# Placing all but seven fix tiles ahead of the last main steps in a GNN layer with layer norm

## The chip, the cores and the metric

The kernel is one program on one core of a Trainium2 chip. The metric is the device time of one execution in microseconds, median of several runs. All times below are microseconds, unless marked ns.

## What is computed

There are 50,000 nodes with 256 float32 features and 12,500 edges with a source, a destination (sorted) and one of eight relations.

```python
hx = jnp.einsum('ni,rio->rno', x, weight)      # 8 relation weights 256x256
msg = hx[edge_type, src]
agg = jax.ops.segment_sum(msg, dst, num_segments=num_nodes)
node_repr = agg * 0.5 ** 0.5 + h_bias + (x @ loop_weight) * 0.5 ** 0.5
out = _layernorm(x + node_repr, axis=-1)
```

The destinations are drawn as 50000 u² with uniform u, and sorted: the low nodes have most of the edges.

## The kernel before

The node rows are worked in 98 blocks of 512 rows, each as two main pairs m (196 in all) of 256 rows. A pair is loaded into `x_in` (SyncE), turned on TensorE into `xt_ps` (L1232), split into a high part (ScalarE, L1082) and a low part (VectorE, L855), multiplied on TensorE with a bias product ahead of it (L1256) and twelve products behind it (L1265) into one of a few PSUM banks `y_ps`. VectorE takes statistics (L862, L876), ScalarE a root, VectorE a reciprocal (L893), and ScalarE scales from the bank into `y_out` (L1113). SyncE stores a block (L472). A bank is free when that scaling is done; beside the fix tiles (which have two banks) main products have four.

The edges are worked in 53 message pairs g of up to 256 edges, sorted by relation: GpSimd gathers source rows (L604), TensorE multiplies with the relation's weight, ScalarE moves the product, GpSimd scatters it (L611) into the table `message_rows` in HBM, in the order of the destinations. Rows of `out` with edges are stored without normalisation (`no_edge` masks the variance), and are completed later, in 99 fix tiles f of 127 edges each:

- SyncE loads the window `message_in` of tile f+6 in step f (L521), and every eight tiles a unit of `ranks` (L517, 256 KB), broadcast to all partitions.
- VectorE builds the compare mask `same` (`same_ranks`, L904), three tiles ahead of use.
- TensorE multiplies mask and window (`fix`, L1290), which adds up the messages of one destination. ScalarE carries row 0 over into the next window (`carry`, L1136), so tile f+1 can't start ahead of tile f's product.
- GpSimd gathers the stored rows of `out` into `y_fix` (`gather_fix`, L628), a ring of 16 tiles, in groups n of four tiles. VectorE adds the product (`add_rows`, L911), which needs the whole group gathered, and takes statistics (L916, L921); ScalarE (L1141), VectorE (L928, L933) and ScalarE (`fix_norm`, L1147) normalise the group, and GpSimd scatters it into `out` (`scatter_fix`, L633).

Every engine runs its own instruction list in order, written by one loop over the same list of steps, `slots` (made by `schedule`). A step holds a message pair, a main pair or neither, and at most one fix tile. Main pair 195 is step 248. The fix tiles begin at step 152; 88 of them lie in the 97 steps 152 to 248, with nine steps without one, about every eleventh. Six empty steps follow (`STORE_LATE`: a block's store is issued six steps behind its last pair), and then the last 11 tiles (`TAIL`), at steps 255 to 265. Within a step each engine does the parts of several earlier steps: VectorE sums tile f in its own step, takes its statistics one step later, the group's aggregate one step behind the group's last tile, reciprocals three steps behind; ScalarE normalises two tiles three steps behind and two four steps behind the group's last tile, which for the first norm is two steps behind the first step of the next group.

A gather of old rows must not see a block that isn't stored. `blocks_for(i)` bounds the rows of an early tile, and its gather waits for that many blocks (`wait_stored`). Before, tiles from `EARLY` = 92 on wait for all 98 blocks. `early_bound` holds the same bounds for VectorE's check of the sorted list, which would open a repair (not run with these inputs). GpSimd's list for the fix tiles is: gather group n+2, scatter group n, for n = 0 to 24. At its end it waits for the last scatters' landing and drains with the end of the block.

## Time and profile before

| | us |
|---|---|
| median of 3 runs | 691.85 (690.63 to 693.29) |
| the profiled execution | 690.3 |
| its span, first to last instruction | 688.6 |
| start of step 151, first with a fix tile after the change | 369.7 |
| last main product done (P) | 641.1 |
| last store issued | 645.7 |
| last scatter issued | 677.3 |
| GpSimd's last drain | 679.9, 8.4 long |

Shares of the span that the engines are busy: TensorE 87%, VectorE 75%, ScalarE 64%, GpSimd 62%. Such a share is an average over stages. A row of the timeline gives an instruction's start and duration, and in brackets how long its engine had been idle and what ended that. For an indirect DMA of GpSimd the row is the issue on the engine, not the transfer.

### The profile page before, as it was taken

The page shows a single profiled execution, that of the slowest core. Times are in us where ns is not written, and L with a number is a line of the kernel's source. Part 1 is how long each engine was busy: PE and PEld are TensorE (multiplying, and loading weights), DVE is VectorE, ACT ScalarE, POOL GpSimd, SP SyncE. Part 2 cuts the span into 40 slices and gives each one's busy share as a digit, 9 for nine tenths or more (in the row PEclk, how much of TensorE's full clock was granted, in tenths as well). Part 3 has the DMA queues.
Part 4 walks back from the last instruction along what each step waited for, and adds up shares of the span by engine and source line. Part 5 has one row for each costly group of instructions (what it writes and reads, how often), then busy time and mean ns, then how long its engine had stood idle before and what let it go on. Part 6 is the DMA issues. An engine that isn't in the chain of part 4 may idle for free. (4 is left out here: it accounts for less than half of the span.)

```text
span 688.6 us, 15464 instructions
## 1 busy us (share of the span) xinstructions
PE 599.7 (87%) x4505; PEld 550.5 (80%) x4505; DVE 519.4 (75%) x1808; ACT 438.5 (64%) x1048; POOL 424.2 (62%) x426
## 2 busy tenths in 40 slices
PE   2998997989999999899999999999999999899440
PEld 1887997888999998899999888787888888787310
DVE  6897756667676666767568998998999989899650
ACT  2444434576777676576666777777777787787640
POOL 1007877777777777777470275666676766666573
PEclk9999998999999999999999999999999999999755
DMA  7447575898798987988678899999999999997621
GB/s 259 150 127 230 199 237 183 294 324 290 267 322 297 312 290 263 296 298 260 225 243 279 269 270 300 296 296 316 314 311 329 318 294 326 324 300 245 196 94 40
DMA packets 70368, 180.42 MB, mean 262 GB/s; under 512 B 12990, under 2 KB 28800, under 8 KB 70287
## 3 DMA queue, kind: packets, MB, share of 16 engines
q1 hardware_dynamic: 50159, 131.75, 58.6%
q0 software_dynamic: 19584, 47.23, 21.0%
q8 instruction: 41, 0.67, 0.4%
q10 hardware_dynamic: 544, 0.44, 0.2%
q14 instruction: 40, 0.33, 0.1%
HBM read 102.23 MB, written 83.47 MB: 270 GB/s over the span
## 5 line engine op out<-in xcount | busy, mean ns | idle before, releaser
L855 DVE TENSOR_TENSOR xt_low<-xt_ps,xt_high 128x512 fp32r<-128x512 f32 x229 | 157.2, 687 | 120.2 <-ACT xt_high L1082 115.8
L1265 PE MATMUL y_ps<-w_low,xt_high 128*128 128x256 f32 x704 | 229.4, 326 | 0.0
L1265 PE MATMUL y_ps<-w_high,xt_high 128*128 128x256 f32 x704 | 199.6, 283 | 0.0
L1265 PE MATMUL y_ps<-w_high,xt_low 128*128 128x256 f32 x704 | 199.1, 283 | 0.0
L1082 ACT ACTIVATE xt_high<-xt_ps 128x512 fp32r<-128x512 f32 x229 | 137.2, 600 | 76.9 <-PE xt_ps L1232 76.7
L1113 ACT ACTIVATE y_out<-y_ps,rstd 128x256 f32<-128x256 f32 x352 | 146.9, 471 | 56.5 <-DVE rstd L893 56.4
L604 POOL DMA_INDIRECT gathered<-in_x,src_at x105 | 114.0, 1086 | 81.1 <-issue 79.0
L633 POOL DMA_INDIRECT out_rows<-y_fix,fix_at x99 | 99.0, 1000 | 96.4 <-ACT y_fix L1147 76.2
L1265 PEld LDWEIGHTS y_ps<-w_low,xt_high 128*128 128x128 f32 x704 | 134.6, 191 | 5.4
L1232 PE MATMUL xt_ps<-ident,x_in 128*128 128x128 f32 (+1 forms) x784 | 119.9, 276 | 20.8 <-DMA x_in<-in_x 6.1
L1265 PEld LDWEIGHTS y_ps<-w_high,xt_low 128*128 128x128 f32 x704 | 134.6, 191 | 3.3
L1265 PEld LDWEIGHTS y_ps<-w_high,xt_high 128*128 128x128 f32 x704 | 134.3, 191 | 0.0
L611 POOL DMA_INDIRECT message_rows<-message_out,edge_at x105 | 107.5, 1023 | 40.6 <-issue 30.3
L862 DVE BATCH_NORM_STATS2 stats<-y_ps 128x6 f32<-128x256 f32 x352 | 130.9, 414 | 0.0
L628 POOL DMA_INDIRECT y_fix<-out_rows,fix_at x99 | 100.6, 1016 | 34.9 <-issue 34.0
L1232 PEld LDWEIGHTS xt_ps<-ident,x_in 128*128 128x128 f32 (+1 forms) x784 | 91.0, 142 | 24.8 <-issue 19.0
L1256 PE MATMUL y_ps<-bias_rows,ones_h 128*128 128x512 bf16 x196 | 75.6, 385 | 21.3 <-ACT y_out L1113 21.0
L1290 PE MATMUL y_ps<-message_in,same 128*128 128x256 f32 x198 | 65.6, 415 | 15.2 <-ACT message_in L1136 12.5
L1265 PE MATMUL y_ps<-w_rel_low,xt_high 128*128 x212 | 64.2, 303 | 0.0
L1265 PE MATMUL y_ps<-w_rel_high,xt_high 128*128 x212 | 59.9, 283 | 0.0
L1265 PE MATMUL y_ps<-w_rel_high,xt_low 128*128 x212 | 59.8, 282 | 0.0
L1147 ACT ACTIVATE y_fix<-y_fix,fix_shift,fix_rstd 128x256 f32<-128x256 f32 x99 | 53.6, 592 | 9.3 <-DVE fix_shift L933 9.3
(171 smaller groups left out, 792.5 us busy)
## 6 DMA issues: line engine op xcount, KB each, us to landing
x_in<-in_x SPq DMA_DIRECT2D x97, 512.0 KB, 5.0
out_rows<-y_out SPq DMA_DIRECT2D x97, 512.0 KB, 5.6
message_in<-message_rows SPq DMA_DIRECT2D x99, 128.0 KB, 5.4
block_space<-out_rows SPq DMA_DIRECT2D x10, 512.0 KB, 6.6
out_rows<-block_space SPq DMA_DIRECT2D x10, 512.0 KB, 4.3
ranks<-rank_table SPq DMA_DIRECT2D x12, 256.0 KB
w_rel<-in_L_gnn_weight SPq DMA_DIRECT2D x1, 2048.0 KB, 13.3
gathered<-in_x,src_at POOLq DMA_INDIRECT x105, 4.4
```

Source lines behind the costliest of these rows:

```text
L604: nc.gpsimd.indirect_dma_start(gathered[:, c % (2 * ROWS_RING), :], None, x, bass.IndirectOffsetOnAxis(ap=src_at[:, c:c + 1], axis=0), bou ...
L611: nc.gpsimd.indirect_dma_start(message_rows, bass.IndirectOffsetOnAxis(ap=edge_at[:, c:c + 1], axis=0), message_out[:, c % (2 * OUT_RING), ...
L628: nc.gpsimd.indirect_dma_start(y_fix[:, i % FIX_RING, :], None, out[0:rows, :], bass.IndirectOffsetOnAxis(ap=fix_at[:, i:i + 1], axis=0), ...
L633: nc.gpsimd.indirect_dma_start(out, bass.IndirectOffsetOnAxis(ap=fix_at[:, i:i + 1], axis=0), y_fix[:, i % FIX_RING, :], None, bounds_chec ...
L855: nc.vector.tensor_tensor(xt_low[:, q % XT_RING, :], xt_ps[q % 2][:, :], xt_high[:, q % XT_RING, :].bitcast(F32), ALU.subtract).then_inc(l ...
L862: last = nc.vector.bn_stats(stats[:, ln_slot(b), 2 * (m % 2) + t, :], product_tile(m_at[m], t))
L1082: nc.scalar.activation(to, xt_ps[q % 2][:, :], ACT.Copy).then_inc(copied, 1)
L1113: last = nc.scalar.activation(y_tile(m, t), product_tile(m_at[m], t), ACT.Copy, scale=rstd[:, ln_slot(b), i:i + 1])
L1232: last = nc.tensor.transpose(xt_ps[q % 2][:, at_column:at_column + parts], rows[t][:, k * P:(k + 1) * P], ident[0:parts, 0:parts])
L1256: nc.tensor.matmul(y_ps[bank[q]][:, :], ones_h[:, :], bias_rows[:, :], start=True, stop=False)
L1265: return nc.tensor.matmul(to, xt[:, at_row:at_row + P], w, start=start, stop=stop)
L1290: nc.tensor.matmul(f_tile(i), same[:, i % WINDOW_RING, :], message_in[:, i % WINDOW_RING, :], start=True, stop=True).then_inc(f_product, 1)
```

## The change

It moves work and adds little: two small selects at the start, for the bounds, and a `drain` on GpSimd.

- `schedule` spreads the fix tiles over the steps up to six ahead of the last main step (`PLAIN_END`), and keeps seven for the tail. Tiles 0 to 91 lie in steps 151 to 242, one in each; steps 243 to 248 hold only main pairs; tiles 92 to 98 lie in steps 255 to 261.
- Gathers: tiles 0 to 87 have stepped bounds, 88 to 91 wait for 88 blocks, 92 to 95 for 95, and 96 to 98 for all 98 (`LACKS_BEFORE`, `LACKS_LAST`, `STEPPED`).
- GpSimd's order at the end: the gathers of groups 23 and 24 stand behind the scatters of groups 21 and 22, no longer ahead.
- The compares of tiles 0 to 31 are made at steps 48 to 79, among the message pairs, and are kept in `w_rel`, which is free then; four rank units are loaded there too, each with a wait for eight compares.
- The last compares (tiles 95 to 98) are built ahead of the first tail tile's sum.
- `nc.gpsimd.drain()` stands behind the last scatter, ahead of the waits for its landing.

```diff
-TAIL = 11
-LAST = 7
+TAIL = 7
+LAST = 3
+PLAIN_END = 6
+LACKS_BEFORE = 10
+LACKS_LAST = 3
+MADE_EARLY = 32
...
-        until = (m + 1 - first) * (fixes - TAIL) // rest
+        until = min(fixes - TAIL, (m + 1 - first) * (fixes - TAIL) // (rest - PLAIN_END))
...
+    STEPPED = EARLY - 8
...
+        MASKS_AT = LISTS_AT + 16
...
+                for u in range(MADE_EARLY // UNIT):
+                    if s == MASKS_AT + (u + 1) * UNIT:
+                        sp.wait_ge(same_built, (u + 1) * UNIT)
+                        load_ranks(u + 2)
...
-                blocks = blocks_for(i) if i < EARLY else BLOCKS
+                blocks = blocks_for(i) if i < STEPPED else BLOCKS - LACKS_BEFORE if i < STEPPED + 4 else BLOCKS - LACKS_LAST if i < EARLY else BLOCKS
...
+            def gather_group(n):
+                for i in group_tiles(n):
+                    if i == 4 * n and n >= 4:
+                        pool.wait_ge(fix_scattered[(n - 4) % 4], fix_gathers(n - 4))
+                    gather_fix(i)
+
             for n in range(FGROUPS):
-                for i in group_tiles(n + 2):
-                    if i == 4 * (n + 2) and n >= 2:
-                        pool.wait_ge(fix_scattered[(n - 2) % 4], fix_gathers(n - 2))
-                    gather_fix(i)
+                if n < FGROUPS - 4:
+                    gather_group(n + 2)
                 for i in group_tiles(n):
                     pool.wait_ge(f_normed, i + 1)
                     scatter_fix(i)
+                if FGROUPS - 4 <= n < FGROUPS - 2:
+                    gather_group(n + 2)
             pool.wait_ge(flag_ready, 1)
             flag = pool.value_load(repair_flag[0:1, 0:1], min_val=0, max_val=1 << 20)
+            nc.gpsimd.drain()
...
-                if s == f_at[0] - 3:
-                    for i in range(3):
+                if s == MASKS_AT:
+                    dve.wait_ge(rel_split, 8)
+                if 0 <= s - MASKS_AT < MADE_EARLY:
+                    same_ranks(s - MASKS_AT)
+                for f in fs:
+                    if MADE_EARLY <= f + 3 < FT - TAIL + 3:
+                        same_ranks(f + 3)
+                if s == f_at[FT - TAIL]:
+                    for i in range(FT - TAIL + 3, FT):
                         same_ranks(i)
```

GpSimd at the end of the fix tiles. `stored0` to `stored3` are the semaphores of the four block buffers, `f_normed` counts normalised tiles, and x4 stands for four of the same. Before, from the gathers of tiles 88 to 91 on (second row):

```order
L633 DMA out_rows<-y_fix,fix_at 50000x256 [waits f_normed] x4
L628 DMA y_fix<-out_rows,fix_at 128x256 [waits stored3,stored2,fix_scattered2]
L628 DMA y_fix<-out_rows,fix_at 128x256 x3
L633 DMA out_rows<-y_fix,fix_at 50000x256 [waits f_normed] x4
L628 DMA y_fix<-out_rows,fix_at 128x256 [waits stored2,stored1,stored3,stored0,fix_scattered3]
L628 DMA y_fix<-out_rows,fix_at 128x256 x3
L633 DMA out_rows<-y_fix,fix_at 50000x256 [waits f_normed] x4
L628 DMA y_fix<-out_rows,fix_at 128x256 [waits fix_scattered0]
L628 DMA y_fix<-out_rows,fix_at 128x256 x2
L633 DMA out_rows<-y_fix,fix_at 50000x256 [waits f_normed] x11
```

And now, again from the gathers of tiles 88 to 91 on (second row):

```order
L652 DMA out_rows<-y_fix,fix_at 50000x256 [waits f_normed] x4
L647 DMA y_fix<-out_rows,fix_at 128x256 [waits stored2,stored3,stored1,fix_scattered2]
L647 DMA y_fix<-out_rows,fix_at 128x256 x3
L652 DMA out_rows<-y_fix,fix_at 50000x256 [waits f_normed] x8
L647 DMA y_fix<-out_rows,fix_at 128x256 [waits stored2,stored1,stored3,stored0,fix_scattered3]
L647 DMA y_fix<-out_rows,fix_at 128x256 x3
L652 DMA out_rows<-y_fix,fix_at 50000x256 [waits f_normed] x4
L647 DMA y_fix<-out_rows,fix_at 128x256 [waits stored1,stored3,stored0,fix_scattered0]
L647 DMA y_fix<-out_rows,fix_at 128x256 x2
L652 DMA out_rows<-y_fix,fix_at 50000x256 [waits f_normed] x7
```

Before, the gathers that want all four buffers' stores stand ahead of 15 scatters; now the scatters of tiles 80 to 87 go ahead of the gathers of 92 to 95, four more scatters ahead of the gathers of 96 to 98, and seven behind them.

VectorE in the loop, from the statistics of the first group to the step of fix tile 5. Before, each step's sum (`y_fix<-y_fix,raw_scale,y_ps`) is followed by a compare (`same<-ranks,row_rank`):

```order
L911 SCALAR_TENSOR_TENSOR y_fix<-y_fix,raw_scale,y_ps 128x256 [waits carried,f_product,fix_gathered1]
L904 TENSOR_SCALAR same<-ranks,row_rank 128x128
L855 TENSOR_TENSOR xt_low<-xt_ps,xt_high 128x512 [waits copied]
L862 BN_STATS stats<-y_ps 128x6 [waits product,moments]
L862 BN_STATS stats<-y_ps 128x6
L876 BN_AGGR mean_var<-stats 128x2 [waits stats_done]
L876 BN_AGGR mean_var<-stats 128x2 x3
L879 TENSOR_TENSOR masked<-mean_var,no_edge 128x4 [waits moments]
L916 BN_STATS fix_stats<-y_fix 128x6 [waits f_summed]
L911 SCALAR_TENSOR_TENSOR y_fix<-y_fix,raw_scale,y_ps 128x256 [waits carried,f_product,fix_gathered1]
L904 TENSOR_SCALAR same<-ranks,row_rank 128x128 [waits f_product,ranks_loaded1]
```

And now in the same part of the program:

```order
L948 BN_AGGR fix_mean_var<-fix_stats 128x2 x3
L938 SCALAR_TENSOR_TENSOR y_fix<-y_fix,raw_scale,y_ps 128x256 [waits carried,f_product,fix_gathered1]
L881 TENSOR_TENSOR xt_low<-xt_ps,xt_high 128x512 [waits copied]
L919 RECIPROCAL rstd<-std 128x4 [waits normed,std_ready]
L888 BN_STATS stats<-y_ps 128x6 [waits product,moments]
L888 BN_STATS stats<-y_ps 128x6
L943 BN_STATS fix_stats<-y_fix 128x6 [waits f_summed]
L938 SCALAR_TENSOR_TENSOR y_fix<-y_fix,raw_scale,y_ps 128x256 [waits carried,f_product,fix_gathered1]
L881 TENSOR_TENSOR xt_low<-xt_ps,xt_high 128x512 [waits copied]
```

The compares are gone from these steps, up to tile 28's; nothing else changed its order on VectorE there.

## Rows read from the trace of the kernel before

**Rows 1.** The page: span and number of instructions.

```profile
span 688.6 us, 15464 instructions
```

**Rows 2.** Waits, 380 to 640 us: us in total, times, longest.

```profile
PEld y_ps L1256 <- ACT y_out L1113: 38.5, 51, 1.8
```

**Rows 3.** Stretches: length; busy PE, PEld, DVE, ACT, POOL; clock, DMA share, GB/s.

```profile
372.20:390.10 17.90, 17.80 (x135) 16.34 (x133) 16.73 (x64) 12.33 (x34) 0.00 (x0) 1.00 0.89 271
508.90:530.40 21.50, 20.27 (x151) 18.39 (x151) 20.39 (x83) 16.85 (x45) 13.55 (x15) 1.00 0.98 326
532.90:555.30 22.40, 21.07 (x153) 18.55 (x152) 20.34 (x82) 17.03 (x45) 14.12 (x14) 1.00 0.96 312
```

**Rows 4.** Timeline of TensorE: start, us, engine, line, operation [idle before].

```profile
352.11 0.38 PE L1256 MATMUL y_ps<-bias_rows,ones_h 128*128 128x512 bf16 x1
...
354.19 0.38 PE L1256 MATMUL y_ps<-bias_rows,ones_h 128*128 128x512 bf16 x1
...
369.68 0.39 PE L1256 MATMUL y_ps<-bias_rows,ones_h 128*128 128x512 bf16 x1 [0.77 <-ACT y_out L1113]
...
641.08 0.60 PE L1290 MATMUL y_ps<-message_in,same 128*128 128x256 f32 x2
```

**Rows 5.** Timeline of ScalarE, GpSimd and VectorE, three fix groups in the loop.

```profile
552.67 1.09 ACT L1147 ACTIVATE y_fix<-y_fix,fix_shift,fix_rstd 128x256 f32<-128x256 f32 x2
...
554.10 1.03 POOL L633 DMA_INDIRECT out_rows<-y_fix,fix_at  x1 [3.90 <-ACT y_fix L1147]
...
559.33 1.05 POOL L628 DMA_INDIRECT y_fix<-out_rows,fix_at  x1 [0.31 <-issue]
...
563.63 1.00 POOL L628 DMA_INDIRECT y_fix<-out_rows,fix_at  x1 [0.30 <-issue]
...
572.77 0.45 DVE L911 SCALAR_TENSOR_TENSOR y_fix<-y_fix,raw_scale,y_ps 128x256 f32<-128x256 f32 x1
```

**Rows 6.** Timeline of SyncE's queue, GpSimd, VectorE and ScalarE in the tail.

```profile
633.40 0.34 SPq L472 DMA_DIRECT2D out_rows<-y_out  x1
...
645.72 0.34 SPq L472 DMA_DIRECT2D out_rows<-y_out  x1
...
649.88 1.04 POOL L628 DMA_INDIRECT y_fix<-out_rows,fix_at  x1 [4.73 <-issue]
...
663.06 1.00 POOL L628 DMA_INDIRECT y_fix<-out_rows,fix_at  x1 [0.30 <-issue]
...
665.70 0.48 DVE L911 SCALAR_TENSOR_TENSOR y_fix<-y_fix,raw_scale,y_ps 128x256 f32<-128x256 f32 x1 [2.86 <-DMA y_fix<-out_rows,fix_at]
...
667.34 1.09 ACT L1147 ACTIVATE y_fix<-y_fix,fix_shift,fix_rstd 128x256 f32<-128x256 f32 x2 [2.21 <-DVE fix_shift L933]
...
677.27 0.98 POOL L633 DMA_INDIRECT out_rows<-y_fix,fix_at  x1 [0.30 <-issue]
```

**Rows 7.** Timeline of TensorE, two neighbouring fix products in the tail.

```profile
650.05 1.19 PE L1290 MATMUL y_ps<-message_in,same 128*128 128x256 f32 x2 [0.72 <-ACT message_in L1136]
651.96 0.77 PE L1290 MATMUL y_ps<-message_in,same 128*128 128x256 f32 x1 [0.72 <-ACT message_in L1136]
```

**Rows 8.** By line: operation xcount, ns min/median/max, first and last start us.

```profile
L1397 POOLq DRAIN  x1: 189/189/189, 0.4 to 0.4; - x1
...
L166 POOLq DRAIN  x1: 8399/8399/8399, 679.9 to 679.9; - x1
...
L672 POOLq EVENT_SEMAPHORE  x3: 42/43/6387, 673.2 to 679.7; - x3
```

**Rows 9.** DMA issues, 400 to 640 us and then 640 to 689: KB, us to landing.

```profile
message_in<-message_rows SPq DMA_DIRECT2D x76, 128.0 KB, 5.8
...
message_in<-message_rows SPq DMA_DIRECT2D x5, 128.0 KB, 2.0
```

**Rows 10.** The compare's line, and TensorE's waits from 140 to 220 us.

```profile
L904 DVE TENSOR_SCALAR same<-ranks,row_rank x99: 275/281/489, 367.4 to 661.8; 128x128 f32<-128x128 f16 x99
...
PE xt_ps L1232 <- DVE xt_low L855: 3.9, 4, 1.4
```

More of the change, by code:

```diff
@@ L158, in gnn_layernorm_kernel @@
     EARLY = (FT - LAST) // 4 * 4
-    EARLY_STEP = BROWS * (blocks_for(EARLY - 1) - blocks_for(AHEAD - 1)) // (EARLY - AHEAD)
-    EARLY_ROW = min(BROWS * blocks_for(i) - EARLY_STEP * i for i in range(EARLY))
+    STEPPED = EARLY - 8
+    EARLY_STEP = BROWS * (blocks_for(STEPPED - 1) - blocks_for(AHEAD - 1)) // (STEPPED - AHEAD)
+    EARLY_ROW = min(BROWS * blocks_for(i) - EARLY_STEP * i for i in range(STEPPED))
     message_rows = nc.dram_tensor("message_rows", (MROWS, D), F32).ap()
@@ L443, in f_tile, with same_tile @@
             return y_ps[4 + i % 2][:, 0:D]
+        def same_tile(i):
+            return w_rel[:, i * P:(i + 1) * P] if i < MADE_EARLY else same[:, i % WINDOW_RING, :]
         def at_slot(s):
@@ L556, in _ @@
                         load_window(f + 6)
-                    if f % UNIT == UNIT - 1 and f // UNIT + 2 < UNITS:
+                    if f >= MADE_EARLY and f % UNIT == UNIT - 1 and f // UNIT + 2 < UNITS:
                         sp.wait_ge(same_built, f + 1)
@@ L597, in _ @@
             pool.wait_ge(bound_made, 2)
+            nc.gpsimd.affine_select(out=early_bound[:, :], in_=early_bound[:, :], compare_op=ALU.is_gt, fill=float(BROWS * (BLOCKS - LACKS_BEFORE)), base=STEPPED,
+                                    pattern=[[0, 1]], channel_multiplier=-1).then_inc(bound_made, 1)
+            pool.wait_ge(bound_made, 3)
+            nc.gpsimd.affine_select(out=early_bound[:, :], in_=early_bound[:, :], compare_op=ALU.is_gt, fill=float(BROWS * (BLOCKS - LACKS_LAST)), base=STEPPED + 4,
+                                    pattern=[[0, 1]], channel_multiplier=-1).then_inc(bound_made, 1)
+            pool.wait_ge(bound_made, 4)
             nc.gpsimd.affine_select(out=early_bound[:, :], in_=early_bound[:, :], compare_op=ALU.is_gt, fill=float(SKIP), base=EARLY,
@@ L902, in same_ranks @@
                     dve.wait_ge(ranks_loaded[(i // UNIT) % 2], 16 * (i // UNIT // 2 + 1))
-                wait(dve, f_product, i - WINDOW_RING + 1)
-                nc.vector.tensor_scalar(same[:, i % WINDOW_RING, :], ranks[:, (i // UNIT) % 2, i % UNIT, :], row_rank[:, i:i + 1], None, ALU.is_equal).then_inc(same_built, 1)
+                if i >= MADE_EARLY:
+                    wait(dve, f_product, i - WINDOW_RING + 1)
+                nc.vector.tensor_scalar(same_tile(i), ranks[:, (i // UNIT) % 2, i % UNIT, :], row_rank[:, i:i + 1], None, ALU.is_equal).then_inc(same_built, 1)
             def add_rows(i):
@@ L950, in prepare_lists @@
                     dve.wait_ge(keys_ready, 1)
-                    dve.wait_ge(bound_made, 3)
+                    dve.wait_ge(bound_made, 5)
                     link(nc.vector.tensor_tensor(key_eq[0:FTP, :], key_f[0:FTP, :], next_f[0:FTP, :], ALU.is_gt))
@@ L1003, in _ @@
                 for f in fs:
-                    add_rows(f)
-                if s == f_at[0] - 3:
-                    for i in range(3):
+                    if f < FT - TAIL:
+                        add_rows(f)
+                if s == MASKS_AT:
[7 more added lines that the diff above has]
+                    for i in range(FT - TAIL + 3, FT):
                         same_ranks(i)
                 for f in fs:
-                    if f + 3 < FT:
-                        same_ranks(f + 3)
+                    if f >= FT - TAIL:
+                        add_rows(f)
                 if s in late_at:
@@ L1289, in fix @@
                 wait(pe, f_summed, i - 1)
-                nc.tensor.matmul(f_tile(i), same[:, i % WINDOW_RING, :], message_in[:, i % WINDOW_RING, :], start=True, stop=True).then_inc(f_product, 1)
+                nc.tensor.matmul(f_tile(i), same_tile(i), message_in[:, i % WINDOW_RING, :], start=True, stop=True).then_inc(f_product, 1)
             def flag_group(k):
```

## The prediction, made before the change was run

> **What bounds the kernel now.** I read the tail first, since most of the change is there, then the loop of main steps with fix tiles, then the drain. A step is one row of the kernel's step list; P is the moment at which TensorE has finished the last main product and takes the next fix tile, 641.1 us [rows 4].
>
> *The end.* The chain that ends last holds only GpSimd scatters, so I followed GpSimd back through its timeline. It stands idle 4.7 us and resumes at 649.88, which is P+8.8, because its gather of tiles 92 to 95 wants the last block stored; that store was issued at 645.72 [rows 6]. From there 22 indirect DMAs (7 gathers, 15 scatters) follow each other at 1.29 us, up to 677.27+0.98 = 678.25, P+37.1 [rows 6]. The fix tiles themselves take 1.91 us a piece there, at half clock (the products of two neighbours start at 650.05 and 651.96) [rows 7], and are not what the end waits for. Then come the landing of the last scatter, at which GpSimd's waits end (679.7), and one drain of 8.40 us [rows 8]. The span ends at 688.6 [rows 1].
>
> *The loop.* From 369.68 to P it takes 271.4 us [rows 4] for steps 151 to 248. TensorE stands idle mostly for a PSUM bank that ScalarE's norm frees, 38.5 us in the loop by the weight loads' row [rows 2]. A plain step takes 2.08 us (352.11 to 354.19) [rows 4], a step with a fix tile 17.9/7 = 2.56 while GpSimd is still, and later 21.5/8 = 2.69 where the groups of four tiles end together with a block, 22.4/8 = 2.80 where they end a step beside one [rows 3]. DMA share is 0.96 to 0.98 in the last two stretches, GpSimd is at it nearly throughout, VectorE is 91 to 95% busy [rows 3]. So four resources are close to each other.
>
> **The change part by part.**
>
> *The tail order (a gain).* Before, all 22 DMAs come behind the last store. Now 92 to 95 wait for block 94 only, and behind the last store there are 3 gathers and 7 scatters. Block 94's store was issued at 633.40, P-7.7 [rows 6]; with plain steps of 2.1 behind it I put it at P-6.3. A store takes 649.88-645.72 = 4.2 us until GpSimd moves on [rows 6], so gathers 92 to 95 run from P-2.1 to P+3.2, scatters 88 to 91 (normalised by then) to P+8.4, and gathers 96 to 98 from P+8.5, just when the last store has landed (P+8.8 before, some 0.5 less now that VectorE and ScalarE have no fix work beside the last block). They end at P+12.4. The first scatter of 92 to 95 stands behind VectorE's sums of tiles 96 and 97: from the end of the last gather (663.06+1.00) to the norm's start (667.34) it was 3.3 us [rows 6], and 0.7 more for the norm and the release. Scatters from P+16.4, seven of them, 6 times 1.285 and 0.98: P+25.1. Gain 37.1-25.1 = **12.0 us**. Cover: the fix chain from P+4.5 in steps of 1.91 has tile 98's product by P+16, its scatter is due at P+24. If block 94's store slips 2 us the gain is 10; it can't be over 12.5, because the last store holds the last three gathers. Range 8 to 12.5.
>
> *Fix tiles denser in the loop (a gain from phase, a loss by density).* Before, 88 tiles lie in 97 steps, and a plain step every eleven shifts the groups against the blocks. Now 92 lie in a row (151 to 242) and every group ends with a block, followed by six plain steps. If nothing new came late, a step would take 2.69. What comes late is GpSimd: scatters of group n, then gathers of group n+3. From the end of a group's first norm (552.67 and half of the 1.09 of two) to the end of the gathers three groups on (563.63+1.00) it is 11.4 us [rows 5]. Then L, the landing. The rows bound L: at least 665.70-664.06 = 1.6 us in the quiet tail, where VectorE waited for it [rows 6]; at most 572.77-564.63 = 8.1, where it did not wait [rows 5]. The nearest load under the same traffic is the message window: 5.8 us from issue to landing in the loop against 2.0 in the tail [rows 9]; 3.8 more than 1.6 gives L = 5.4, which I take. By the code a group's first norm comes two steps behind the first sum of the next group, so eight steps must hold 2 steps + 11.4 + L. With 5.6+11.4+5.4 = 22.4 us that is 2.80 a step, over 2.69. VectorE will wait some 0.4 us per group for its gathers.
>
> In the Trainium skill, "Perfetto Trace Analysis", section "DMA Instruction — SWDGE (GPSIMD)", the end of such a row is the end of descriptor generation and not of the transfer. By that rule L has to be added to every gather's row; the 1.6 us above agree.
>
> *The compares leave the loop.* The first 32 of 99 compares (0.28 us each [rows 10]) move to steps 48 to 79, their four rank loads too. VectorE gets 9 us back in steps 151 to 182, so these can go at 2.56 until the same loop of gathers binds (from the fourth group): (5.4+11.4+5.4)/8 = 2.78. Where they go to, TensorE waited for VectorE 3.9 us in four waits within 80 us [rows 10]; 32 times 0.28 = 9.0 us is the upper bound of the cost, 0 the lower. Most of it stands beside idle VectorE time, so I take **+0.7**. SyncE's wait for the eighth compare holds block loads that are four blocks ahead; nothing.
>
> Loop: 12 steps of 2.56, 19 of 2.78, 61 of 2.80, 5 plain of 2.1 and the last product 1.6: 30.7+52.8+170.8+10.5+1.6 = 266.4 against 271.4. Gain **5.0**, with L = 6.0 it is none.
>
> *The drain.* It now starts when the engine has finished its last scatter, not 1.7 us later after the landing (678.25 to 679.9 [rows 6, 8]). The end of the program drains once more. A GpSimd with nothing behind it drained in 0.19 us at the start [rows 8]; the other bound is 8.40 again. I take 0.2, with another 0.2 for the waits behind: gain 1.7-0.4 = **1.3**. Nearest is 0.19, as nothing is issued between the two.
>
> *Two more selects on GpSimd* at the start stand in its long wait for the lists: nothing.
>
> Sum on the profiled execution, 690.3: -12.0-5.0-1.3+0.7 = 672.7. It is 1.5 below the median of the runs (691.85); I add half of that: **673.5**.
>
> **The rivals.**
>
> *A: gathers land in time.* L at 4.5 or less: steps of 2.63 (GpSimd's own eight DMAs take 10.5 us per group) and then 2.69: 81.5+164.1+12.1 = 257.7, gain 13.7, time 664 to 665. For it: the two stretches at 2.69. Against it: each held only about two groups before a plain step gave slack back. In the Trainium skill, "DMA: Bandwidth & Descriptors", section "Where 436 GB/s comes from", HBM allows about 358 GB/s per core, over the 326 of the aligned stretch; by that rule the loop would have room and this rival would be the likelier. But the share of 0.98 speaks against that.
>
> *B: density eats it up.* L = 6.0 to 6.3: step 2.88 to 2.91, loop within a few us of before; 678 to 682.
>
> *C: the second drain costs 8.4 again.* Then the time is 8.2 more than forecast, 681 to 682. For: the one late drain that is seen stands behind hundreds of indirect DMAs, and nothing tells what it does in its 8.4 us. Against: nothing stands between the two.
>
> *D: slower than before.* The loop of scatter, gather, landing and sum feeds itself: later gathers push sums, norms, scatters. The rest gains 12.6 us, so the loop must reach 284 us, 3.01 a step in 80 steps; that is from L = 7.1. At L = 7.9 a step is 3.11, the time 699. Against: the load that I took L from has 5.8 as its median, and slower steps mean fewer bytes per us.
>
> **How the numbers follow.** Forecast 0.51, A 0.22, B 0.12, C 0.11, D 0.04. A measurement of this kernel can tell about 0.5% (3.5 us) from no change. A, B, C and the forecast are all faster by more; two of B and C together can come near: faster 0.93, same 0.03, slower 0.04. The range goes from A to B and C: 663 to 684.
>
> **What would show it.** The last scatter ends 25 us behind the last main product, GpSimd resumes with three gathers at about P+8.5; a new wait of VectorE's sum for the gather, up to 0.5 us per group in the loop; steps of 2.8; the compares of 32 tiles before 220 us without longer steps; a GpSimd drain of 8.4 us that starts with the last scatter's end, and a short one. I am wrong if steps 183 to 242 take 2.7 (A) or over 2.95 (D), if the last drain is long again (C), or if gathers 96 to 98 start later than P+11.

## The result and the profile after

| | before | after |
|---|---|---|
| median of 5 runs, us | 691.50 (690.63 to 693.29) | 686.08 (685.17 to 687.65) |
| the profiled execution, us | 690.3 | 687.5 |
| its span | 688.6 | 685.8 |

The ratio is 0.9925, with a 95% interval of 0.9902 to 0.9948: 5.4 us faster, where 18 were forecast, and outside the range of 663 to 684. The tail and the drain came out as forecast. Nearly the whole miss is in the loop. Of all executions below one ran in a slower state, of copyfirst (696.14 us, granted clock 0.953), and it is left out of that kernel's median and ratio.

The page of the changed kernel answers to [rows 1]:

```profile
span 685.8 us, 15466 instructions
```

The timeline of TensorE (start, duration, operation, idle before) answers to [rows 4]. A row L1291 is the bias product that opens a main pair; the last row is the first fix product behind the last main product, so it marks P:

```profile
372.45 0.39 PE L1291 MATMUL y_ps<-bias_rows,ones_h 128*128 128x512 bf16 x1
...
387.63 0.39 PE L1291 MATMUL y_ps<-bias_rows,ones_h 128*128 128x512 bf16 x1
...
399.06 0.39 PE L1291 MATMUL y_ps<-bias_rows,ones_h 128*128 128x512 bf16 x1 [0.46 <-ACT y_out L1148]
...
458.75 0.38 PE L1291 MATMUL y_ps<-bias_rows,ones_h 128*128 128x512 bf16 x1
...
503.02 0.39 PE L1291 MATMUL y_ps<-bias_rows,ones_h 128*128 128x512 bf16 x1 [0.65 <-ACT y_out L1148]
505.54 0.38 PE L1291 MATMUL y_ps<-bias_rows,ones_h 128*128 128x512 bf16 x1
508.38 0.39 PE L1291 MATMUL y_ps<-bias_rows,ones_h 128*128 128x512 bf16 x1 [0.16 <-ACT y_out L1148]
510.92 0.38 PE L1291 MATMUL y_ps<-bias_rows,ones_h 128*128 128x512 bf16 x1
514.72 0.39 PE L1291 MATMUL y_ps<-bias_rows,ones_h 128*128 128x512 bf16 x1 [0.66 <-ACT y_out L1148]
...
637.07 0.39 PE L1291 MATMUL y_ps<-bias_rows,ones_h 128*128 128x512 bf16 x1 [0.59 <-ACT y_out L1148]
...
651.48 0.60 PE L1325 MATMUL y_ps<-message_in,same 128*128 128x256 f32 x2
```

Step 151 starts at 372.45, 2.8 us later than before (369.68 [rows 4]). From there to P it takes 279.0 us against 271.4, so the loop lost 7.6 us where a gain of 5.0 was forecast. And it became regular: 503.02 to 514.72 is one group of four steps, 11.70 us, in the pattern 2.52, 2.84, 2.54, 3.80, and the same four lengths return, to 0.02 us, until the fix tiles end. In steps without a compare a group takes 11.43 us (387.63 to 399.06).

GpSimd's timeline in the tail answers to [rows 6], with the sum that waits for the last gathers:

```profile
647.60 1.04 POOL L647 DMA_INDIRECT y_fix<-out_rows,fix_at  x1 [7.03 <-DMA out_rows<-y_out]
...
659.41 1.04 POOL L647 DMA_INDIRECT y_fix<-out_rows,fix_at  x1 [1.53 <-DMA out_rows<-y_out]
...
662.08 1.00 POOL L647 DMA_INDIRECT y_fix<-out_rows,fix_at  x1 [0.31 <-issue]
664.73 0.48 DVE L938 SCALAR_TENSOR_TENSOR y_fix<-y_fix,raw_scale,y_ps 128x256 f32<-128x256 f32 x1 [2.01 <-DMA y_fix<-out_rows,fix_at]
...
675.60 0.98 POOL L652 DMA_INDIRECT out_rows<-y_fix,fix_at  x1 [0.31 <-issue]
```

Seen from P = 651.48, gathers 92 to 95 start at P-3.9, gathers 96 to 98 at P+7.9, and seven scatters end the list at 675.60+0.98 = 676.58, P+25.1. Before it was P+37.1. The drains, by line (ns, start), answer to [rows 8]:

```profile
L694 POOLq DRAIN  x1: 12816/12816/12816, 672.2 to 672.2; - x1
...
L171 POOLq DRAIN  x1: 41/41/41, 685.5 to 685.5; - x1
```

The record of the new drain starts while scatters are still queued, so its end is what counts: 672.2+12.8 = 685.0, 8.4 us behind the last scatter. The program's own drain behind it takes 0.04 us. From the last scatter's end to the end of the span it is 685.75-676.58 = 9.2 us; before it was 688.58-678.25 = 10.3.

On the two profiled executions: start of step 151 +2.8, loop +7.6, tail -12.0, end -1.2, together -2.8 us (688.6 to 685.8). The medians are 5.4 apart, so the two executions don't show all of it.

The waits from 380 to 640 us (us in total, times, longest) answer to [rows 2]:

```profile
PEld y_ps L1291 <- ACT y_out L1148: 33.2, 45, 1.1
...
DVE xt_low L881 <- ACT xt_high L1117: 24.3, 44, 1.0
...
ACT y_fix L1182 <- DVE fix_shift L960: 14.4, 22, 0.7
```

Two things are to be read here. No row has VectorE's sum waiting for a gather, which was the mechanism of the forecast. And the counts are multiples of the 22 or so groups: the fix norm waits for the shift 22 times, once in each group, the split (`xt_low`) for the copy (`xt_high`) 44 times, twice in each. Before, the first of these was 6.7 us in 10 waits and the second 19.8 in 31. Waits that come once or twice in every group hint at a chain that closes on itself.

### The profile page after: what moved, and what is told of

It is laid out like the page before. It is cut to its first block, busy times and chain, and to the rows that moved or that the text cites. A ratio compares the mean times of both kernels' runs of the same rounds, so it can differ in the third digit from the quotient of the medians.

```text
span 685.8 us, 15466 instructions
## 1 busy us (share of the span) xinstructions
PE 600.8 (88%) x4505; PEld 549.9 (80%) x4505; DVE 519.0 (76%) x1808; ACT 437.2 (64%) x1048; POOL 423.8 (62%) x428
## 4 chain that ended last, share of the span: by engine, by line
DVE 31%; PE 27%; issue 18%; ACT 17%; DMA 3%; POOL 1%; POOLq 0%; DVEq 0%; ACTq 0%
PE y_ps L1300 18%; DVE stats L888 10%; ACT xt_high L1117 6%; PE xt_ps L1267 6%; DVE xt_low L881 5%; ACT y_out L1148 4%; ACT y_fix L1182 3%; DVE mean_var L902 2%; DVE fix_stats L943 2%; PE y_ps L1291 2%; ACT message_out L1163 2%; DVE rstd L919 1%; DVE y_fix L938 1%; DMA work<-in_edge_type 1%; DVE fix_mean_var L948 1%
## 5 line engine op out<-in xcount | busy, mean ns | idle before, releaser
L623 POOL DMA_INDIRECT gathered<-in_x,src_at x105 | 112.0, 1067 | 79.8 <-issue 75.5
L1291 PE MATMUL y_ps<-bias_rows,ones_h 128*128 128x512 bf16 x196 | 75.4, 385 | 19.3 <-ACT y_out L1148 18.1
L1325 PE MATMUL y_ps<-message_in,same 128*128 128x256 f32 x134 | 44.7, 417 | 10.8 <-ACT message_in L1171 7.0
```

Source lines behind the costliest of these rows:

```text
L623: nc.gpsimd.indirect_dma_start(gathered[:, c % (2 * ROWS_RING), :], None, x, bass.IndirectOffsetOnAxis(ap=src_at[:, c:c + 1], axis=0), bou ...
L1291: nc.tensor.matmul(y_ps[bank[q]][:, :], ones_h[:, :], bias_rows[:, :], start=True, stop=False)
```

## The chain of one group

The chain of work, in order of time, in one period of the changed kernel (start, us, what; "issue" is time in which nothing that the profile shows is waited for):

```profile
521.52 0.04 DVE xt_low L881
521.56 0.57 issue
522.13 0.77 DVE stats L888 x2
...
527.56 0.17 DVE fix_rstd L955
527.73 0.65 DVE stats L888 x2
528.38 0.07 DVE fix_shift L960
...
528.49 0.48 issue
528.98 0.19 ACT y_fix L1182
...
529.47 0.57 ACT xt_high L1117
...
532.11 0.59 ACT y_fix L1182
532.70 0.49 ACT xt_high L1117
...
533.22 0.04 DVE xt_low L881
```

It starts at a split at 521.52 and is back at a split at 533.22, 11.70 us later, and no instruction of TensorE is in it. VectorE takes the statistics, makes the reciprocal and the shift of the fix group behind the main statistics of the same step; ScalarE waits for the shift, normalises fix tiles ahead of its copy of the next turned pair; VectorE's split waits for that copy, and the next statistics stand behind the split. "Issue" has 36.0% of this chain, but it is not idle time as a whole. In two of its longest pieces (0.57 us from 521.56, 0.48 us from 528.49) the engine is at work, by the timelines of VectorE and ScalarE:

```profile
521.52 0.69 DVE L881 TENSOR_TENSOR xt_low<-xt_ps,xt_high 128x512 fp32r<-128x512 f32 x1 [0.81 <-ACT xt_high L1117]
...
528.47 1.09 ACT L1182 ACTIVATE y_fix<-y_fix,fix_shift,fix_rstd 128x256 f32<-128x256 f32 x2 [0.67 <-DVE fix_shift L960]
```

So the chain is mostly work of two engines in turn, and each idles mainly where it waits for the other.

That is the theory that the experiments test (**the chain**). Its rivals: **the late gathers** (the forecast's own mechanism), **the traffic** (DMA share 0.98 in these steps), and **TensorE**, busiest by the first row below. VectorE is hardly less busy (42.29 of 46.80 us there, TensorE 42.61), but its load alone isn't the bound: phase and halfnorm give it the same instructions, and their loops are 7.0 and 9.4 us shorter.

## The experiments

The second column is the start, in the timeline of VectorE, of the split (`xt_low`) of step 153's main pair; "loop" is from there to the start of the split of step 248's pair, 95 steps. For the kernel before they are 370.15 and 635.65, for the changed one 372.91 and 646.41. The last scatter is the end of its issue on GpSimd. Ratios are to the kernel before, timed beside each. Its median was 691.50 beside the changed kernel, 688.74 beside phase, dmalight, shiftfirst and nomask, 689.98 beside copyfirst, spread, nodrain and drainmid, and 689.92 beside the other four. So medians of different series can differ by up to 3 us with no cause in the kernel; there the loop and the ratio are safer.

| kernel | split 153 | loop | last scatter | median us | ratio, 95% |
|---|---|---|---|---|---|
| before | 370.15 | 265.5 | 678.3 | 691.50 | 1 |
| after | 372.91 | 273.5 | 676.6 | 686.08 | 0.9925 (0.9902 to 0.9948) |
| phase | 372.90 | 266.5 | 670.3 | 679.19 | 0.9814 (0.9761 to 0.9867) |
| dmalight | 373.35 | 273.5 | 677.0 | 687.13 | 0.9956 (0.9925 to 0.9988) |
| shiftfirst | 373.25 | 271.4 | 675.0 | 686.25 | 0.9936 (0.9912 to 0.9960) |
| nomask | 369.67 | 275.2 | 675.0 | 686.68 | 0.9955 (0.9931 to 0.9979) |
| copyfirst | 372.61 | 274.1 | 677.6 | 688.48 | 0.9983 (0.9947 to 1.0019) |
| spread | 370.88 | 266.3 | 674.5 | 685.94 | 0.9944 (0.9922 to 0.9967) |
| nodrain | 369.94 | 273.5 | 673.5 | 688.84 | 0.9981 (0.9953 to 1.0009) |
| drainmid | 372.47 | 273.7 | 676.4 | 687.14 | 0.9975 (0.9949 to 1.0002) |
| halfnorm | 374.54 | 264.1 | 668.8 | 677.89 | 0.9823 (0.9806 to 0.9839) |
| halfprod | 372.50 | 273.2 | 675.9 | 685.68 | 0.9928 (0.9906 to 0.9950) |
| phaseshift | 371.55 | 263.8 | 665.9 | 676.92 | 0.9803 (0.9771 to 0.9835) |
| oldtail | 373.50 | 273.5 | 688.3 | 697.51 | 1.0103 (1.0084 to 1.0122) |

### What sets the dense step

**dmalight: less traffic.** Three quarters of each window's columns are not loaded.

```diff
-                sp.dma_start(message_in[:, i % WINDOW_RING, :], message_rows[i * RUN:i * RUN + P, :])...
+                sp.dma_start(message_in[:, i % WINDOW_RING, 0:64], message_rows[i * RUN:i * RUN + P, 0:64])...
```

> The changed kernel whose message windows are loaded with 64 of 256 columns, so the products of the fix tiles use old data in the other columns; 96 KB less per fix step, about an eighth of the bytes of a step. Theory traffic: with a DMA share of 0.98 in the loop the step shrinks, from 2.92 to 2.69 or less, and the kernel is 15 us or more faster. Theory ring: the step stays 2.92 within 0.03, the share falls to about 0.87 and the kernel is as fast as the changed one, within 2 us. Theory gathers: landing gets shorter, steps go to 2.7 to 2.8.

The stretch of four groups from 466.0 to 512.8 (length; busy PE, PEld, DVE, ACT, POOL; clock, DMA share, GB/s), in the changed kernel:

```profile
466.00:512.80 46.80, 42.61 (x307) 37.22 (x306) 42.29 (x169) 35.73 (x94) 32.19 (x33) 1.00 0.98 313
```

and in dmalight:

```profile
466.00:512.80 46.80, 42.36 (x301) 37.27 (x306) 42.27 (x171) 35.74 (x92) 32.20 (x33) 1.00 0.90 279
```

The traffic falls from 313 to 279 GB/s and the share from 0.98 to 0.90, and the loop takes 273.5 us as before. The traffic doesn't set the step. Rival A took the limit of 358 GB/s (the Trainium skill, "DMA: Bandwidth & Descriptors", section "Where 436 GB/s comes from") as a sign of room, and the forecast held the share of 0.98 against it. The 313 GB/s measured lie below the page's figure, and this run agrees with it as far as it goes: the share was high, and there was room. How near the limit was no run here shows.

**halfnorm: an instruction of the chain made shorter.** The norm of each fix tile covers 128 of 256 columns; the other half is left as it was.

```diff
                 y = y_fix[:, i % FIX_RING, :]
+                y = y_fix[:, i % FIX_RING, 0:P]
```

> The changed kernel with one edit: ScalarE normalises only 128 of the 256 columns of each fix tile (the other half of the fix sums is left as it was). Chain between VectorE and ScalarE: the four fix norms stand in the chain that repeats every four dense steps, each gets about 0.13 us shorter, so four steps fall from 11.69 to about 11.2 us (2.80 us a step), the loop ends some 8 to 10 us earlier, total 676 to 679 us. If TensorE, the traffic or the gathers set the step, it stays at 2.92 us and the total within 1.5 us of 686 us.

The norm's line in halfnorm (ns, min/median/max):

```profile
L1183 ACT ACTIVATE y_fix<-y_fix,fix_shift,fix_rstd x99: 477/488/495, 391.3 to 661.8; 128x128 f32<-128x128 f32 x99
```

and in the changed kernel:

```profile
L1182 ACT ACTIVATE y_fix<-y_fix,fix_shift,fix_rstd x99: 584/596/602, 389.6 to 670.1; 128x256 f32<-128x256 f32 x99
```

A norm got 0.108 us shorter, 0.84 ns for each column left out; that is the 0.833 ns per element of the Trainium skill, "ScalarE: Activation LUTs", section "Step-by-step: what each stage is for". Four in a group make 0.43 us. Two splits of halfnorm that are four steps apart:

```profile
510.03 0.68 DVE L881 TENSOR_TENSOR xt_low<-xt_ps,xt_high 128x512 fp32r<-128x512 f32 x1
...
521.30 0.68 DVE L881 TENSOR_TENSOR xt_low<-xt_ps,xt_high 128x512 fp32r<-128x512 f32 x1
```

A group takes 521.30-510.03 = 11.27 us, against 11.70: 0.43 less, to the hundredth what the four norms saved. The groups without a compare show the same once more, 11.01 us against 11.43:

```profile
406.60 0.69 DVE L881 TENSOR_TENSOR xt_low<-xt_ps,xt_high 128x512 fp32r<-128x512 f32 x1 [0.80 <-ACT xt_high L1117]
...
417.61 0.69 DVE L881 TENSOR_TENSOR xt_low<-xt_ps,xt_high 128x512 fp32r<-128x512 f32 x1 [0.80 <-ACT xt_high L1117]
```

The loop is 9.4 us shorter, the median 8.2 us. ScalarE is idle a quarter of this stretch in the changed kernel (35.73 of 46.80 us busy), and yet each 0.1 us on it counted in full. It may not go on so: in halfnorm the chain that the profile follows from 521.3 to 533.0 us is TensorE's for 98%, so that at 11.27 us a way through TensorE is about as long.

**halfprod: the control on the busiest engine.** TensorE's fix product covers 128 of 256 columns; the other half of the sums is left out.

```diff
-                nc.tensor.matmul(f_tile(i), same_tile(i), message_in[:, i % WINDOW_RING, :], ...)
+                nc.tensor.matmul(f_tile(i)[:, 0:P], same_tile(i), message_in[:, i % WINDOW_RING, 0:P], ...)
```

> The changed kernel with one edit: TensorE's product for each fix tile computes 128 of its 256 columns (the other half of the fix sums is left out). It is the control to the run above: TensorE is the busiest engine of the dense steps, but the chain theory has no instruction of TensorE in the chain, so the step stays at 2.92 us within 0.02 and the total at 685 to 687 us. If TensorE sets the step, each dense step gets shorter by about 0.1 us for one saved half product, and the loop ends about 8 us earlier.

The same stretch in halfprod:

```profile
466.00:512.80 46.80, 39.31 (x299) 36.67 (x305) 42.26 (x169) 35.78 (x92) 32.16 (x33) 1.00 0.96 311
```

TensorE is busy 39.3 us in place of 42.6 (16 tiles, two instructions for each, and 0.1 us less for an instruction). The loop: 273.2 in place of 273.5. The busiest engine gave 3.3 us back in this stretch, and the step took nothing of it. The chain that the profile follows in halfprod runs in part through TensorE all the same (its main products have 15 to 30% in five stretches of 20 us between 440 and 620), at the same period of 11.70 us. So several ways through the engines are about equally long, and the view of one chain proves little by itself; the proof is in halfnorm and halfprod together.

**phase: the same tiles, one step later.** A group then ends a step beside a block's last pair and no longer with it. There are as many tiles and the same instructions; five plain steps are left at the end in place of six.

```diff
-        until = min(fixes - TAIL, (m + 1 - first) * (fixes - TAIL) // (rest - PLAIN_END))
+        until = min(fixes - TAIL, (m - first) * (fixes - TAIL) // (rest - PLAIN_END))
```

> The changed kernel with its 92 dense fix tiles one step later (152 to 243), so that every group of four ends one step beside a block's end; nothing else differs. In the changed kernel a dense step takes 2.86 without and 2.92 with a compare, and VectorE never waits for a gather. Theory ring: the step's length comes from a loop of waits between VectorE and ScalarE (group statistics, shift, norm, copy of the next turned pair, split), so it depends on how groups lie against blocks. Then the dense step changes, to 2.76 to 2.85, the value of the off-beat stretches before (22.4 us for eight), and the kernel is 5 to 10 us faster. Theory traffic: steps are as long as the bytes need; 2.92 stays and the time is that of the changed kernel within 1 us. Theory gathers (the one forecast): 2.92 stays too.

The loop falls from 273.5 to 266.5 us and the median by 6.9. Waits of this kernel, 380 to 640 us:

```profile
DVE xt_low L881 <- ACT xt_high L1117: 17.8, 24, 0.9
...
DVE y_fix L938 <- DMA y_fix<-out_rows,fix_at: 1.3, 2, 0.8
```

The fix norm's wait for the shift is gone (14.4 us in the changed kernel), and the split waits 24 times, not 44. Most groups with a compare now take 11.42 us in place of 11.70, and those without one 10.86 in place of 11.43.

**shiftfirst** and **phaseshift: the shift ahead of the main statistics**, alone and with the later phase.

```diff
                     fix_reciprocals(group_end[s - 3])
+                    fix_shifts(group_end[s - 3])
                 if kind_before == "m" and before >= HOLD:
                     take_stats(before)
-                if s - 3 in group_end:
-                    fix_shifts(group_end[s - 3])
```

> The changed kernel with VectorE's shift of a fix group directly behind the reciprocal it needs, ahead of the main pair's statistics and no longer behind them. Theory ring: ScalarE waits for that shift 0.65 us once in every group of the dense loop, and the chain of waits runs through it; with it 0.3 to 0.7 us earlier, four steps take 11.1 to 11.5 in place of 11.69, and the kernel is 4 to 12 us faster. Theories traffic and gathers: 2.92 a step stays, the time is that of the changed kernel.

> The kernel with each fix group placed one main step later, and with the fix tiles' shift (two small VectorE instructions) moved directly behind its reciprocal, ahead of the main statistics. If the chain between VectorE and ScalarE sets the dense step, the two small edits add up: dense steps of 2.72 to 2.87 us in place of 2.92, a total of 676 to 681 us. If the later phase alone is what counts, the same as with the phase alone, about 679 to 680 us. If the late gathers or the traffic set the step, it stays at 2.92 us and the total at about 686 us.

Alone it cuts the wait for the shift from 14.4 us to 2.3, but shortens the loop by 2.1 us only (to 271.4), and the median doesn't move; 4 to 12 us were expected. Groups take 11.65 us with a compare (11.70 in the changed kernel) and 11.20 without (11.43). The trace shows a way round the shift that is nearly as long: the chain of one period, 521.18 to 532.85 us, goes from VectorE's compare to TensorE's fix product, by ScalarE's scaling of `y_out` to the bias product and twelve main products (1.43 us), and back to VectorE. So the chain above is one of at least two, 0.05 us apart in the groups with a compare. With the later phase the loop is 263.8 us and the median 676.92, the best of all versions, 1.97% below the kernel before. Whether it is better than phase alone isn't settled; the intervals overlap.

**copyfirst: ScalarE's copy ahead of the fix norms.** This takes the norms out of the way of the copy, one step later.

```diff
                 copy_xt(s + 2)
+                for after in (4, 5):
+                    if s - after in group_end:
+                        for i in list(group_tiles(group_end[s - after]))[2 * (after - 4):2 * (after - 3)]:
+                            fix_norm(i)
...
-                    if s - after in group_end:
-                        for i in list(group_tiles(group_end[s - after]))[2 * (after - 3):2 * (after - 2)]:
-                            fix_norm(i)
```

> The changed kernel with ScalarE's norms of a fix tile behind the next step's copy of the turned pair, no longer ahead of it. In the dense loop ScalarE waits 0.65 us for VectorE's shift with that copy queued behind, and VectorE waits 0.56 us for the copy, twice in four steps. Theory ring: both waits go, four steps take 10.5 to 11.1 in place of 11.7, the loop is 12 us or more shorter and the total 670 to 676. If the ring closes by another way (norm of the main pairs behind the reciprocal), 2.85 to 2.92 stays and the total is that of the changed kernel within 3 us.

Nothing gained, where 12 us and more were expected. Its waits, 380 to 640 us, have a row that the changed kernel lacks:

```profile
DVE y_fix L938 <- DMA y_fix<-out_rows,fix_at: 19.5, 11, 3.3
```

With the norms a step later, scatters and gathers come a step later, and VectorE waits for gathers 11 times. By the splits of every fourth step about half of the groups take 10.4 to 10.7 us, as the chain theory wanted, and the others 11.5 to 14.7. So the mechanism of the forecast exists, about one step away: in the changed kernel it is covered.

### The early compares

**nomask**: all compares are made in the loop again.

```diff
-MADE_EARLY = 32
+MADE_EARLY = 0
...
+                if s == f_at[0] - 3:
+                    for i in range(3):
+                        same_ranks(i)
```

> The changed kernel without the early compares: all compares three tiles ahead in the loop, rank units loaded there, as before. If the early compares and their rank loads are what delays step 151 (372.4 against 369.7 before), it begins at 369.5 to 370.0 here. In steps 151 to 182 the ring then has the compare in it as in the later steps: 2.92 in place of 2.86, 1.5 to 2 us. Together within 1.5 us of the changed kernel, rather faster. If the delay had another cause, step 151 stays at 372.

The loop takes 1.7 us more and step 153 comes 3.2 us earlier; the medians differ by 0.6 us. The expectation, 1.5 to 2 us in the loop for the compares, came. What the compares cost among the message pairs isn't settled: nodrain and halfnorm have the same instructions as the changed kernel up to there, and reach the split of step 153's pair at 369.9 and 374.5 us, so one profile can't tell 3 us. In sum, moving them is worth nothing that can be measured.

### The tail and the plain steps at its start

**oldtail**: the changed kernel with the old places and the old bound (98 blocks) for the gathers of tiles 92 to 98.

```diff
-... BLOCKS - LACKS_LAST if i < EARLY else BLOCKS
+... BLOCKS
...
-                if n < FGROUPS - 4:
+                if n < FGROUPS - 2:
...
-                if FGROUPS - 4 <= n < FGROUPS - 2:
-                    gather_group(n + 2)
```

> The changed kernel with the order of the last seven fix tiles as before the change: tiles 92 to 98 are gathered in the old places and wait for all 98 blocks. It prices the tail alone. By the prediction's sum for the tail, the last scatter ends about 36 to 37 us behind the last main product in place of 25.1 us, so the total is about 697 us, 11 to 12 us slower than the changed kernel. If the tail's gain came from the fuller loop rather than from the order of these seven tiles, the total stays within 3 us of 686 us.

The loop is the same to 0.1 us and all of the difference stands in the tail: the last scatter ends at 688.3 in place of 676.6, the median is 11.4 us higher, and the kernel is slower than the one before. GpSimd waits for the last store, and then has all the rest to do:

```profile
659.93 1.04 POOL L647 DMA_INDIRECT y_fix<-out_rows,fix_at  x1 [30.45 <-DMA out_rows<-y_out]
```

So the tail's order carries the change; without it the denser loop alone would be a loss.

**spread**: no plain steps; the 92 tiles lie up to the last main step.

```diff
-PLAIN_END = 6
+PLAIN_END = 0
```

> The changed kernel with its 92 fix tiles spread over all 97 main steps again (five steps without one between them, none at the end), seven tiles in the tail, the tail order, the early compares and the drain kept. Theory ring: the plain steps change the groups' place against the blocks and let the chain between VectorE and ScalarE fall behind and catch up; a step is 2.75 to 2.83 as before, the loop takes 267 to 272 us against 273.5 of the changed kernel (and 265.5 of the kernel before), and the total is 3 to 7 us under the changed one. If instead each fix tile in the loop simply costs its share (92 against 88), the step is 2.85 and the total equals the changed one within 1 us.

The loop takes 266.3 us, 7.2 less: steps without a fix tile stand among the others again, and the groups shift against the blocks. But the last scatter ends 37.2 us behind the split of step 248's pair in place of 30.2, as the fix tiles reach up to the last step: behind P GpSimd still issues 21 indirect DMAs, against 15 in the changed kernel. The two cancel, and the 3 to 7 us that were expected of the whole kernel didn't come.

### The drain

**nodrain** takes the new drain away; **drainmid** adds one at the first fix group, long before the end.

```diff
-            nc.gpsimd.drain()
```

```diff
+                if n == 0:
+                    nc.gpsimd.drain()
```

> The changed kernel without the added drain. From the last scatter's end to the end of the span it was 10.3 us before and 9.2 in the changed kernel. If the drain's place is what gave that, it is 10.3 here and the total is 1.2 us above the changed kernel; if the last section is shorter for another reason, it stays at 9.2.

> The changed kernel with one more drain on GpSimd ahead of the first fix scatter, where the engine has nothing to do for 25 us, behind 222 of the 408 indirect DMAs. Theory fixed: a drain behind indirect DMAs takes 8.4 us each time; then the late one is 8.4 again behind the last scatter and nothing changes, as the new one is hidden. Theory backlog: a drain works off what the DMAs since the last drain left; then the new one takes 4 to 5 us in the idle stretch and the late one is about 4 us in place of 8.4, and the kernel is 4 us faster.

In nodrain the program's own drain is long again, and from the last scatter's end to the end it is 10.3 us in place of 9.2 (by line, ns, start):

```profile
L171 POOLq DRAIN  x1: 8399/8399/8399, 675.2 to 675.2; - x1
```

These 1.2 us are read from profiles. The medians can't show them: nodrain's is 2.8 us over the changed kernel's, but from another series, and drainmid, which has the new drain, stands between the two at 687.14.

In drainmid the record of the drain in the middle lasts 9.7 us, beside GpSimd's idle time. As at the end, it starts while DMAs ahead of it are still queued, here the last four gathers:

```profile
L688 POOLq DRAIN  x1: 9738/9738/9738, 360.0 to 360.0; - x1
...
364.24 1.00 POOL L647 DMA_INDIRECT y_fix<-out_rows,fix_at  x1 [0.30 <-issue]
```

It ends at 360.0+9.74 = 369.74, 4.5 us behind the last gather's end (365.24). The one behind the last scatter still ends 8.1 us behind it (684.5 less 676.4), against 8.4 in the changed kernel. Neither theory fits both numbers: a fixed price of 8.4 us fails in the middle, and a backlog would have made the late drain about 4 us. An early drain saves at most 0.3 us of the late one; what the length of a drain depends on stays open.

## Why the prediction was wrong

**The tail: right, and to the tenth by luck.** Forecast P+25.1, measured P+25.1; three gathers at P+8.5, measured P+7.9. Tiles 92 to 95 were gathered 1.8 us earlier than forecast. The last gathers ended 0.8 us earlier than forecast (663.08 = P+11.6 for P+12.4), and from there to the first of the seven scatters (667.80) it took 4.7 us for 4.0: VectorE and ScalarE took the 3.3 us that were forecast up to the norm's start (666.37), but the norm and the release 1.4 in place of 0.7. The two cancel. oldtail confirms the price: 11.4 us by the medians for 12.0 forecast.

**The drain: right.** Gain forecast 1.3, measured 1.2 on two profiled executions. Rival C didn't come.

**Before step 151: unsettled.** Forecast +0.7, profile +2.8, of which one profile can't tell 3.

**The loop: wrong, by 12.6 us, and this decides the case.** By the bias rows above, in the forecast's own terms:

| steps | forecast | measured | from |
|---|---|---|---|
| the first 31 | 83.5 | 86.3 | 372.45 to 458.75 |
| the next 61 | 170.8 | 178.3 | 458.75 to 637.07 |
| plain steps and last product | 12.1 | 14.4 | 637.07 to 651.48 |
| sum | 266.4 | 279.0 | |

The step that failed is the sentence "If nothing new came late, a step would take 2.69", and with it the choice of the loop of scatter, gather, landing and sum as what binds. 2.69 came from one stretch of eight steps [rows 3], against 2.80 for another whose groups end a step beside a block, and so the forecast counted it as a gain that every group would now end with a block. The phase run shows the reverse: with the same tiles a step beside, the loop is 7.0 us shorter. The bias rows of the kernel before show what the stretch was:

```profile
485.84 0.39 PE L1256 MATMUL y_ps<-bias_rows,ones_h 128*128 128x512 bf16 x1 [0.46 <-ACT y_out L1113]
...
508.91 0.39 PE L1256 MATMUL y_ps<-bias_rows,ones_h 128*128 128x512 bf16 x1 [0.82 <-ACT y_out L1113]
...
530.37 0.39 PE L1256 MATMUL y_ps<-bias_rows,ones_h 128*128 128x512 bf16 x1 [0.58 <-ACT y_out L1113]
...
575.02 0.39 PE L1256 MATMUL y_ps<-bias_rows,ones_h 128*128 128x512 bf16 x1 [0.21 <-ACT y_out L1113]
577.55 0.38 PE L1256 MATMUL y_ps<-bias_rows,ones_h 128*128 128x512 bf16 x1
580.39 0.39 PE L1256 MATMUL y_ps<-bias_rows,ones_h 128*128 128x512 bf16 x1 [0.16 <-ACT y_out L1113]
582.92 0.38 PE L1256 MATMUL y_ps<-bias_rows,ones_h 128*128 128x512 bf16 x1
586.72 0.39 PE L1256 MATMUL y_ps<-bias_rows,ones_h 128*128 128x512 bf16 x1 [1.55 <-ACT y_out L1113]
```

The 36 steps from 485.84 (step 193) to 586.72 average 2.80 us, with three plain ones among them. Of the 29 stretches of eight steps in it the one from 508.91 to 530.37 is the shortest (21.46 us; the longest has 23.07), and a plain step, 200, stands right ahead of it. And in steps 225 to 228, from 575.02 to 586.72, where a group ends with a block at step 226, stand 2.53, 2.84, 2.53 and 3.80: the very pattern, 11.70 us, that the changed kernel repeats until its fix tiles end (503.02 is step 197, and a group ends with a block at step 198). It is no single case: steps 185 to 188 take 11.71 us in the same pattern. Before, a step without a fix tile every nine or ten steps (200, 209 and 219 here; the "about every eleventh" above is too wide) broke it up again. The change took those steps out of the row, and so every group fell into it. It is about the slowest that the trace of before holds: no four steps in a row there take more than 11.74 us.

The terms that were mis-sized are then these: 19 steps of 2.78 and 61 of 2.80, where the steps with a compare took 2.92 and those without one 2.86, from step 157 on; and the plain steps, taken as 2.1 from a stretch without fix work, which took 2.3 us more in sum. In these TensorE waits 3.6 us for a bank, in three waits. What makes ScalarE late there wasn't tested.

**The gathers as the new wait: not there.** The forecast expected VectorE to wait 0.4 us per group; the waits have no such row. The loop of gathers stayed shorter than the 11.7 us of the chain, and copyfirst shows it about a step away. Rivals B and D also have a slip in their sums: they keep the two steps at 5.6 us while the steps get longer. With two steps in the loop's own length a step is (11.4+L)/6, which gives B 2.90 to 2.95, lets D begin at L = 6.7 in place of 7.1, and leaves the forecast's 2.80 as it is.

**The landing, L.** In the tail the sum at 664.73 waited for a gather that ended on GpSimd at 663.08: 1.65 us, as before (1.6). Under traffic it stays unmeasured.

**The compares.** The gain was forecast as 2.80-2.56 in twelve steps and a little after: 3.3 us. It is 1.7 (nomask), since the chain and not VectorE's busy time sets the step: a group without compares takes 11.43 us for 11.70, so that 0.28 us of compare per step saves 0.07.

**The rivals.** B gave 678 to 682 by a step of 2.88 to 2.91 and came nearest in numbers (2.92), but by another mechanism: B rested on a late landing. A had the weakness of the same 2.69. D's gather loop didn't come.

## What to carry to other kernels

Where engines hand work to each other in a fixed pattern, take the step's length over whole periods of that pattern, and look at the longest period in the trace as well as at the mean: a change that makes the row regular repeats one of them every time. An engine that is busy 90% need not be the bound (halfprod), and one that is idle a quarter of the time can be (halfnorm); waits whose count is a multiple of the number of groups hint at it, and shortening one instruction of the suspected chain tests it. When work is moved for the tail's sake, try its phase against the other periods too: here one step of shift gained 6.9 us more, where the whole change had gained 5.4 (1.1% and 0.75% by the ratios).

## What the hardware showed that was not expected

- A drain of GpSimd ended 8.4 us behind the last scatter's end (8.1 with another drain in the middle), 4.5 us behind the last of 222 indirect DMAs, a gather, in the middle of the program, and took 0.04 us when no DMA was issued since the last drain. The record of a drain can start while DMAs ahead of it are still being issued, so its length is not its price.
- A DMA share of 0.98 at 313 GB/s wasn't a limit: at 0.90 and 279 GB/s the same steps take the same time.
- The part of the program ahead of the fix tiles varies far more between executions than the loop: the same instructions took 4.6 us more in halfnorm than in nodrain, while the 95 steps behind agree to 0.2 us in five kernels (273.5 in the changed one, dmalight, nodrain and oldtail, 273.7 in drainmid).
